# A graph network's out-degrees, counted in another stage

## What was changed

Out-degrees are no longer counted in the pass. In the build, each chunk gets 16 more products: the one-hot of the low source part, `hot_lo`, is multiplied with a weight that is zero but for one column of ones, so that row k of a PSUM bank becomes the histogram of tile k of 128. After every 8 chunks ScalarE copies this bank to `step_deg`. All tiles of a column share one source block by construction, so that 34 products with `step_hot` (a one-hot of that block, made in the tables of the list) give the out-degrees ahead of the pass. The setup no longer makes the low and high source parts by step. The units done ahead go from 102 (34 up to the build, 68 in it) to 110 (38 and 72); 92 are left for the pass. Its core:

```diff
-TURNS = [(k, c, min(c + 4, NSC)) for k in range(4) for c in range(0, NSC, 4)]
+TURNS = [(k, c, min(c + 4, NSC)) for k in range(2) for c in range(0, NSC, 4)]
-KEPT_SORT, KEPT_KEYS = 30, 4
-KEPT_BUILD = LBODIES
+KEPT_SORT, KEPT_KEYS = 34, 4
+KEPT_BUILD = LBODIES + 4
...
# SyncE
-            with sp.Fori(0, LBODIES // 2, 1) as i:
+            with sp.Fori(0, KEPT_BUILD // 2, 1) as i:
                 for part in range(2):
                     keep_unit(sp.snap(i + KEYS_AFTER // 2), part)
...
-            with sp.Fori(0, ITERS // 2, 1) as k:
+            rest = KEPT - KEPT_AHEAD
+            with sp.Fori(0, rest // 2, 1) as k:
                 for half in range(2):
                     keep_unit(sp.snap(k + KEPT_AHEAD // 2), half)
                     load_body(sp.snap(k * 2 + (1 + half)))
+            for i in range(rest + 1, ITERS):
+                load_body(i)
...
# TensorE, build
-            def build_chunk(r, i):
-                n1 = pe.snap(i * RING + (r + 1))
+            def build_chunk(c, i):
+                r = c % RING
+                n1 = pe.snap(i * (2 * RING) + (c + 1))
                 pe.wait_ge(hot, n1)
                 for j in range(BANKS_A):
+                    if j == BANKS_A - 1:
+                        if c == 0:
+                            pe.wait_ge(deg_free, i)
+                        for t in range(CH):
+                            k = c * CH + t
+                            m = mm(ps[:, BANKS_A, 0:P], marks[:, P - 1 - k:2 * P - 1 - k], hot_lo[:, r % 2, t // 2, :, t % 2],
+                                   start=(k == 0), stop=(k == P - 1))
+                        if c == 2 * RING - 1:
+                            m.then_inc(deg_full, 1)
                     pe.wait_ge(bank_free[j], n1)
...
# TensorE, ahead of the pass, and in it
+            pe.wait_ge(deg_free, LBODIES // 2)
+            for c in range(LCOLS):
+                m = mm(ps[:, 3, 0:NB], step_deg[:, c * P:(c + 1) * P], step_hot[:, c, :], start=(c == 0), stop=(c == LCOLS - 1))
+            m.then_inc(s_setup_pe, 1)
-            def count_sources(q, i):
-                pe.wait_ge(histo[q], i + 1)
-                for t in range(GROUP):
-                    mm(ps[:, 3, 0:NB], src_lo[:, q % 2, t // 2, :, t % 2], src_hi[:, q % 2, t // 2, :, t % 2], start=False, stop=False,
-                       skip_group_check=True)
...
-                count_sources(q, i)
                 pe.wait_ge(msgs[q], i + 1)
...
# VectorE, setup
-            chain(v.tensor_scalar(int_lo, steps_src, P - 1, None, ALU.bitwise_and))
-            chain(v.tensor_scalar(int_hi, steps_src, P.bit_length() - 1, None, ALU.logical_shift_right))
-            chain(v.tensor_scalar(f_pen, f_dst, float(P - 1), BIG, ALU.subtract, ALU.mult))
-            chain(v.tensor_tensor(f_hi, f_hi, f_pen, ALU.max))
-            chain(v.scalar_tensor_tensor(out=f_hi, in0=f_dst, scalar=-BIG, in1=f_hi, op0=ALU.mult, op1=ALU.max))
...
# VectorE, tables of the list
+                chain(v.tensor_copy(step_hi[:, PAIR_COLS:], missing))
+                chain(v.tensor_tensor(step_hot, bc(step_hi, NB), mid(iota[:, 0:NB], LCOLS), ALU.is_equal))
...
# VectorE, pass
-                    compare(src_lo[:, q % 2, :, :, :], lo_s, now + q * GROUP)
                     if old:
                         add(p, 3, pi, w, width)
-                    compare(src_hi[:, q % 2, :, :, :], hi_s, now + q * GROUP, NB).then_inc(histo[q], 1)
                     messages(q, i, H0, C0, 0, gath0)
```

More of the change, by code:

```diff
@@ L119 @@
 LTURNS = [(k, c, min(c + 8, LCOLS)) for k in range(2) for c in range(0, LCOLS, 8)]
-assert KEYS_AFTER % 2 == 0 and LBODIES % 2 == 0 and ITERS % 2 == 1 and 2 * ITERS == KEPT == KEPT_AHEAD + ITERS - 1
+assert KEYS_AFTER % 2 == 0 and LBODIES % 2 == 0 and ITERS % 2 == 1 and 2 * ITERS == KEPT and KEPT_BUILD % 2 == 0 and LCOLS * 2 == LBODIES
 assert LISTS[-1][0] * P * P <= EDGES and MORE_LISTS % 2 == 0 and MORE_LISTS < W_LISTS and LIST_GROUPS < W_ROW and PAIRS < 4095
@@ L171, in gnn_stack @@
         src_s = sb("src_s", [P, STEPS + BODY], I32)
-        drel_s, lo_s, hi_s = (sb(n, [P, STEPS + BODY], BF16) for n in ("drel_s", "lo_s", "hi_s"))
+        drel_s = sb("drel_s", [P, STEPS + BODY], BF16)
         rows = sb("rows", [2, STEPS + BODY], I32)
@@ L180, in gnn_stack @@
         ones = sb("ones", [P, P])
-        zero_bf = sb("zero_bf", [P, P], BF16)
+        marks = sb("marks", [P, 2 * P], BF16)
+        zero_bf = marks[:, P:]
         eps = sb("eps", [P, 1])
@@ L206, in gnn_stack @@
         eattr = sb("eattr", [P, BODY, D])
[L208 to L215, removed]
         prod = tab[:, 0:GROUP * D].rearrange("p (j c) -> p j c", j=GROUP)
@@ L256, in gnn_stack @@
         msgs = sems("msgs", GROUPS)
-        histo = sems("histo", GROUPS)
+        deg_full = sem("deg_full")
+        deg_free = sem("deg_free")
         eloaded = sems("eloaded", GROUPS)
@@ L307, in gnn_stack @@
             "p (c e) -> p c e", c=NSC).bitcast(I32) for i in range(2))
-        int_lo = acc[:, 0:NSC * P].rearrange("p (c e) -> p c e", c=NSC).bitcast(I32)
-        int_hi = acc[:, NSC * P:2 * NSC * P].rearrange("p (c e) -> p c e", c=NSC).bitcast(I32)
         f_src, f_dst = (part[:, 0:2 * NSC * P].bitcast(F32).rearrange("p (c e) -> p c e", c=NSC) for part in qparts[0:2])
-        f_lo = tmp[:, :, :].rearrange("p a b -> p (a b)")[:, 0:NSC * P].rearrange("p (c e) -> p c e", c=NSC)
-        f_hi = tmp[:, :, :].rearrange("p a b -> p (a b)")[:, NSC * P:2 * NSC * P].rearrange("p (c e) -> p c e", c=NSC)
-        f_pen = acc[:, 2 * NSC * P:3 * NSC * P].rearrange("p (c e) -> p c e", c=NSC)
         mx_col = sb("mx_col", [P, 2], I32)
@@ L353, in gnn_stack @@
         paircol_i, hi_off, w_off = (small(MCOLS).bitcast(I32) for _ in range(3))
+        step_hi = small(LCOLS // 2).bitcast(BF16)
+        step_hot = eattr[:, :, :].rearrange("p s c -> p (s c)")[:, 0:LCOLS * NB // 2].bitcast(BF16).rearrange("p (c h) -> p c h", c=LCOLS)
+        step_deg = qparts[1][:, 0:LS]
+        past_n = tab[:, LS + 2 * P:LS + 2 * P + PAIR_COLS * NV].rearrange("p (c v) -> p c v", c=PAIR_COLS)
         past_v, past_w = (tab[:, LS + i * MCOLS * (NV - 1):LS + (i + 1) * MCOLS * (NV - 1)].rearrange(
@@ L565, in _ @@
             g.memset(ones[:, :], 1.0).then_inc(s_const, 1)
-            g.memset(zero_bf[:, :], 0.0).then_inc(s_const, 1)
+            g.memset(marks[:, :], 0.0).then_inc(s_const, 1)
             g.memset(eps[:, :], 1e-5).then_inc(s_const, 1)
@@ L577, in _ @@
             g.tensor_copy(ident_bf[:, :], ident[:, :]).then_inc(s_const, 1)
+            g.memset(marks[:, P - 1:P], 1.0).then_inc(s_const, 1)
             pool.wait_ge(s_ready, READY["tiles"])
@@ L673, in _ @@
                     m = nc.tensor.transpose(ps[:, n % 8, (c - c0) * P:(c - c0 + 1) * P],
-                                            (f_src, f_dst, f_lo, f_hi)[k][:, c, :], ident[:, :])
+                                            (f_src, f_dst)[k][:, c, :], ident[:, :])
                 m.then_inc(s_setup_pe, 1)
@@ L791, in _ @@
                 pe.wait_ge(s_lcols[k], len(LTURNS) // 2)
-            with pe.Fori(0, LBODIES, 1) as i:
-                for r in range(RING):
-                    build_chunk(r, i)
+            pe.wait_ge(s_const, 11)
+            with pe.Fori(0, LBODIES // 2, 1) as i:
+                for c in range(2 * RING):
+                    build_chunk(c, i)
             pe.wait_ge(s_wrap, 64)
             pe.wait_ge(s_ready, READY["listed"])
-            mm(ps[:, 3, 0:NB], zero_bf[:, :], zero_bf[:, 0:NB], start=True, stop=False, skip_group_check=True)
-            def count_sources(q, i):
-                pe.wait_ge(histo[q], i + 1)
-                for t in range(GROUP):
-                    mm(ps[:, 3, 0:NB], src_lo[:, q % 2, t // 2, :, t % 2], src_hi[:, q % 2, t // 2, :, t % 2], start=False, stop=False,
-                       skip_group_check=True)
+            pe.wait_ge(deg_free, LBODIES // 2)
+            for c in range(LCOLS):
+                m = mm(ps[:, 3, 0:NB], step_deg[:, c * P:(c + 1) * P], step_hot[:, c, :], start=(c == 0), stop=(c == LCOLS - 1))
+            m.then_inc(s_setup_pe, 1)
             def slot0(q, i, last=False):
@@ L825, in _ @@
                 slot0(q, ITERS - 1, last=True)
-            mm(ps[:, 3, 0:NB], zero_bf[:, :], zero_bf[:, 0:NB], start=False, stop=True,
-               skip_group_check=True).then_inc(s_setup_pe, 1)
             def list_pass(number):
@@ L953, in store_chunk, with copy_chunk, copy_degrees @@
                 act.dma_start(alist[:, bass.ds(n * (CH * P), CH * P)], made[:, r, :]).then_inc(chunk_moved[r], 16)
-            def copy_chunk(r, i, first=False):
-                n1 = i * RING + (r + 1) if first else act.snap(i * RING + (r + 1))
-                act.wait_ge(chunk_moved[r], i * 16 + 16 if first else act.snap(i * 16 + 16))
+            def copy_chunk(c, i, first=False):
+                keep = (lambda x: x) if first else act.snap
+                r, n = c % RING, keep(i * (2 * RING) + c)
```

(42 more changed lines are left out.)

## The computation

```python
# layer 0: attention
e = leaky_relu(a_src[src] + a_dst[dst]); ex = exp(e - segment_max(e, dst)[dst])
out = segment_sum(h[src] * ex / segment_sum(ex, dst)[dst], dst)
# layer 1: graph convolution
out_deg = segment_sum(ones, src)
in_deg  = segment_sum(ones, dst)
agg = segment_sum(feat[src] * clip(out_deg, 1) ** -0.5, dst) * clip(in_deg, 1) ** -0.5
# layer 2: attention with edge attributes; layer 3: two normalised convolutions
```

## Where the time went without the edit

| what | value |
|---|---|
| median of 3 runs | 6513.01 us (6504.66 to 6513.97) |
| the profiled execution | 6512.48 us |
| its span in the trace | 6510.7 us |
| PE busy | 5028.3 us (77%) |
| DVE busy | 4745.5 us (73%) |
| POOL busy | 3305.1 us (51%) |
| ACT busy | 2282.9 us (35%) |

### Its profile

One profiled execution on the slowest core, in us unless ns is written; L12 is line 12 of the kernel. 1 busy time (PEld: TensorE's weight loads), 2 busy tenths in 40 slices (PEclk: granted clock), 3 DMA queues, 4 the chain that ended last, 5 costly groups with the idle time before them and its releaser, 6 DMA issues.

```text
span 6510.7 us, 154980 instructions
## 1 busy us (share of the span) xinstructions
PE 5028.3 (77%) x41308; PEld 4321.7 (66%) x41309; DVE 4745.5 (73%) x14127; ACT 2282.9 (35%) x4082; POOL 3305.1 (51%) x3313
## 2 busy tenths in 40 slices
PE   2111666679999994999788888888888859998997
PEld 1111555578888883777677777777777747776775
DVE  7896999989999999666566666666666666665665
ACT  1000888855555553000344444444444430001000
POOL 5775777776777771000177777777777720000000
PEclk7555666655555555999799999999999969998998
DMA  4222888855555552788344444444444428885886
GB/s 86 67 63 42 290 290 290 290 168 141 141 142 142 142 141 65 245 268 264 111 118 118 117 118 118 117 118 117 118 118 117 117 59 267 268 261 175 268 268 203
DMA packets 758654, 1069.19 MB, mean 164 GB/s; under 512 B 346604, under 2 KB 488588, under 8 KB 758478
## 3 DMA queue, kind: packets, MB, share of 16 engines
q1 hardware_dynamic: 588210, 679.98, 34.8%
q0 software_dynamic: 131200, 245.76, 16.6%
q10 hardware_dynamic: 39168, 142.62, 5.4%
HBM read 831.94 MB, written 235.96 MB: 164 GB/s over the span
## 4 chain that ended last, share of the span: by engine, by line
PE 29%; DVE 27%; POOL 24%; issue 15%; DVEq 3%; DMA 1%; ACT 1%; SPq 0%; ACTq 0%; POOLq 0%
POOL gath L634 24%; PE ps L835 14%; PE ps L853 10%; DVE qp L1354 5%; DVE acc L1101 4%; DVE onehot_f L1494 4%; DVE gath L1494 2%; DVEq L378 2%; PE ps L773 2%; PE ps L663 2%; DVE logit L1560 1%; DVE logit L1573 1%; DVE dvals L1555 1%; DVE msg L1535 1%; DVE onehot L1080 1%
## 5 line engine op out<-in xcount | busy, mean ns | idle before, releaser
L624 POOL DMA_INDIRECT kept_rows<-table,src_s x1616 | 1690.4, 1046 | 662.1 <-issue 487.5
L634 POOL DMA_INDIRECT gath<-table,src_s x1616 | 1545.2, 956 | 549.5 <-issue 492.0
L710 PE MATMUL ps<-msg,onehot_f 128*128 128x101 f32 (+1 forms) x6464 | 1300.7, 365 | 42.6 <-DVE msg L1535 16.8
L710 PEld LDWEIGHTS ps<-msg,onehot_f 128*128 128x128 f32 x6464 | 1157.2, 269 | 113.9 <-DVE msg L1535 96.4
L835 PE MATMUL ps<-qp,tab 128*128 128x288 bf16 x6120 | 843.7, 287 | 141.7 <-DVEq L1072 141.7
L1620 DVE TENSOR_REDUCE msg<-ps 128x96 f32<-128x288 f32 x1473 | 664.8, 451 | 306.9 <-issue 163.8
L944 ACT ACTIVATE onehot_f<-onehot 128x512 f32<-128x512 bf16 x808 | 887.5, 1099 | 0.0
L1101 DVE TENSOR_TENSOR acc<-acc,ps 128x101 f32 (+1 forms) x3232 | 824.8, 255 | 39.5
L1723 DVE TENSOR_TENSOR tab<-gath,ps 128x384 f32<-128x384 f32 x404 | 223.9, 554 | 786.1 <-DMA gath<-table,src_s 778.6
L835 PEld LDWEIGHTS ps<-qp,tab 128*128 128x128 bf16 x6120 | 600.1, 98 | 295.4 <-issue 142.5
L948 ACT ACTIVATE msg<-logit 128x16 f32<-128x16 f32 (+1 forms) x808 | 179.7, 222 | 1640.9 <-DVE logit L1737 1126.6
(11 more groups left out here) (267 smaller groups left out, 6789.4 us busy)
## 6 DMA issues: line engine op xcount, KB each, us to landing
tab<-alist SPq DMA_DIRECT2D x612, 320.0 KB
alist<-tmp ACTq DMA_DIRECT2D x272, 512.0 KB
tab<-alist SPq DMA_DIRECT2D x528, 256.0 KB
fetch<-kept_rows SPq DMA_DIRECT2D x202, 400.0 KB, 3.2
gath<-fetch SPq DMA_DIRECT2D x404, 200.0 KB
eattr<-in_edge_attr SPq DMA_DIRECT2D x1616, 48.0 KB
onehot_f<-alist SPq DMA_DIRECT2D x153, 288.0 KB, 3.2
onehot_f<-alist SPq DMA_DIRECT2D x132, 256.0 KB, 3.5
```

Of the source, the lines that this page charges most:

```text
L624: pool.indirect_dma_start(kept_rows[:, n % 2, t, :], None, table[0], bass.IndirectOffsetOnAxis(ap=src_s[:, s:s + 1], axis=0)).then_inc(gat ...
L634: pool.indirect_dma_start(gath[:, q * GROUP + j, 0:2 * D], None, table[1], bass.IndirectOffsetOnAxis(ap=src_s[:, s:s + 1], axis=0)).then_i ...
L710: m = mm(ps[:, 6 + q % 2, t * PITCH:t * PITCH + width], onehot_f[:, q, t, :], source(t), start=True, stop=True)
```

## A guess before measuring

It took VectorE to hold the build and GpSimd's gathers to become the attention pass's pace. 10 (setup) + 100 (pass) - 10 (build), some 100 to 110 us off, gave 6,405 us, range 6,345 to 6,480.

## Measured

The kernel needs nearly the same time, 0.3% less.

The changed kernel took 6,496.27 us, median of 19 runs (6,475.73 to 6,502.94), beside 6,513.97 us for the kernel before in the same rounds: a ratio of 0.997 (95% interval 0.9963 to 0.9977). So it is faster, by some 18 us and not by the 108 that were forecast.

The account below looks back on a forecast made before the run.

Parts of the forecast that it names:

- The comparisons cost 0.5 us a group, so that the compute of a body of four groups falls to 9.5 us: Attention pass: removing two comparisons (418 and 253 ns, counted 0.5 us) and four TensorE products cuts body compute from 11.6 us.
- GpSimd then sets the pace, at 10.4 us for a unit of eight gathers: Attention pass: one unit of kept rows per body, at 1.30 us a gather, makes GpSimd the pace.
- In the build GpSimd's 72 units are just about the length of the stage, so little is lost: Build: 72 units at 1.27 us a gather take 729 us, about the stage's length.
- The build fits under VectorE if TensorE's clock rises, and takes 10 us more: Build: doubled products need about 2.2 us a chunk at full clock, under VectorE; 10 us for last bank, copies, table work.
- The way by which the kernel would have been slower, TensorE at 3.25 us a chunk: Build: clock stays near 0.68, 272 chunks gain 0.75 us each, 204 us more, about 6,600 us; slower 0.10.
- About 10 us off the setup: Setup: about five VectorE passes over 1,664 columns and eight small copies go, in a chain the sort waits for.
- 100 off the pass: Attention pass: about 120 us shorter, less 20 us allowed for the two loops waiting on each other.
- its gain of 1.1 us a body: Attention pass: 92 bodies with units left gain 1.1 us each; 9 free bodies gain 2.1 us each.

## Review

### Why the prediction was wrong

A time shorter by 108 us was forecast; it became shorter by 18. The main cause is that VectorE's two comparisons stood mostly in its waits. Put back alone, without the products, they made the first attention pass as long as it was before the change (1,176 us against 1,178) and 52 us longer than without them. That is 0.13 us for each of 404 groups, though the two instructions take 0.67 us. The second cause is a wait of 33 us that the change itself put ahead of the pass, where GpSimd was not done with the source rows that it gathers under the build: with 68 units of eight gathers there in place of 72 the wait was 4 us, and the kernel took 6,461 us, 35 us less; in the traces this gap became 29 us shorter.

Point by point:

- **The comparisons cost 0.5 us a group, so that the compute of a body of four groups falls to 9.5 us.** This step failed. It subtracted what the comparisons hold up when instructions stand back to back, and put the waits that would come to light at nothing. But VectorE works in order through chains whose links wait for each other: additions 0.39 us apart, logit steps in between, then ScalarE's exponential, then the messages. The comparisons ran while these were pending. In an undisturbed group 0.50 us of comparisons went, and 0.32 us of bare waits came in their place: 0.14 for the addition in front, 0.07 for the exponential, 0.11 ahead of the next group. The last group of a body gained nothing, as the idle time at the turn of VectorE's loop grew from 0.20 to 0.50 us. A body came to 11.1 us, and not to 9.5 or to the 10.4 at which GpSimd was to take over. VectorE was busy for 94% of the pass before and for 87% after; the drop is waits coming to light.
- **GpSimd then sets the pace, at 10.4 us for a unit of eight gathers.** The size of the term was right: in a kernel whose messages did not wait for their own exponentials, GpSimd ran without a wait at 10.3 us a unit, and the body took just that. But the changed kernel never came down to it, and GpSimd went on waiting for buffers for 81 of 800 us.
- **In the build GpSimd's 72 units are just about the length of the stage, so little is lost.** This failed too. The 729 us that were worked out stood against a build of 680 us from first to last one-hot, or some 695 from the end of the list's tables (at about 640 us) to the first step of the pass. They begin only when GpSimd is done with 34 gathers of keys for the list, at 610 us, which would still have ended near 1,339. But the 576 gathers took 757 us: the first of them were held up (two took 6.2 and 6.9 us), and those of the build came 1.28 us apart and not 1.27. The pass may not load its first rows before the last of the 72 units is stored, and it was stored at about 1,369 us, 36 us behind the last one-hot. The gap between build and pass grew by 29.6 us. The four units were not needed ahead: with them left to the pass it was 1,127 us long against 1,124.
- **The build fits under VectorE if TensorE's clock rises, and takes 10 us more.** Right: the granted clock was 1.00 in place of 0.68, the 32 products of a chunk took 2.0 us (2.2 forecast), and the build took 9.3 us more. What these 9.3 us are made of no run shows. The way by which the kernel would have been slower, TensorE at 3.25 us a chunk, did not come about.
- **About 10 us off the setup.** Only in part borne out: the sort began at 104 to 112 us in the traces of the changed kernel and its four variants, at 117 in the one trace of before, and from there to the build they took 3 to 4 us more. The build began 0.8 us earlier in the changed kernel and 3 to 9 us earlier in the variants, and a single trace of before does not say more.

The forecast's own terms (10 off the setup, 100 off the pass, 10 more in the build) make 100 us and not 108, and its gain of 1.1 us a body would be 1.2 by its own 11.6 and 10.4; neither explains the miss. The sum with the terms as measured is -0.8 + 9.3 + 29.6 - 53.5 + 2.8 = -12.6 us in the two traces (ahead of the build, build, gap, pass, rest), and -18 us in the medians. That TensorE sets the group would have been another explanation, as it was busy for 93% of the pass. Four products per group put back into its stream, without the comparisons, left the rate of the groups as it was (865 additions in 600 us against 867), while the granted clock went from 0.58 to 0.69. TensorE then waited 119 us in 800 for messages, in place of 87, and in the run with 68 units a clock of 0.52 went with the same 2.76 us a group.

The Trainium skill, page "Perfetto Trace Analysis", section "Optimization Strategy", advises to find the gaps on the engine that is being optimised, and what they wait for. In the changed kernel's trace this finds them: VectorE's idle time ahead of the groups' first steps was 56.8 us in 800. In the trace of before it was 25.0, as the comparisons filled such gaps; there the starts of a group's first three additions, 0.39 and 0.40 us apart at a duration of 0.26 (1807.42, 1807.81 and 1808.21 us), were what told of them ahead of the prediction, and not the durations of what stood between.

### What to carry to other kernels

What an instruction in an in-order stream costs is the time by which it moves the start of its successor when that one's other inputs are ready, not its duration and not the engine's busy share: here two comparisons of 0.67 us cost 0.13. Before taking one out, ask for what each following instruction would then wait. Work done ahead under another stage has to end with that stage: count it from when its engine is free. If a loop must finish it before the next stage loads, what is left over delays the start: here four units too many, of some 10 us each, delayed it by 29 us. Leaving them to the later stage, which had room for them, made that one 3 us longer.

### What was not expected of the hardware

Short dependent additions on VectorE come 0.39 us apart though one takes 0.26. This is the end of the pass in the changed kernel, the last four additions in a row, grouped in one line of the timeline:

```profile
2496.86 1.43 DVE L1109 TENSOR_TENSOR acc<-acc,ps 128x101 f32 x4
```

1.43 = 0.26 + 3 x 0.39 us. An instruction whose inputs are ready starts 0.17 us behind an addition (1803.70 to 1803.87), so that waiting by a semaphore for the addition in front goes with starts 0.22 us later. No run takes out the semaphore alone. The Trainium skill, page "VectorE: DVE Perf Modes", section "The DRAIN you can't avoid", states of eight copies, timed with a semaphore after each and with one after the last, that "the semaphore costs nothing extra here". For these additions, which wait for it, this trace has the 0.22 us, and its numbers decide.

TensorE's granted clock moved without moving the time of a group in the first attention pass. Without the comparisons 0.52, 0.58 and 0.69 went with 2.76, 2.77 and 2.77 us, the 0.69 in the run with the four products more; with the comparisons 0.50 and 0.56 both went with 2.90 us.
